# Lists of token numbers spread by transfers, a three-deep gather, and both routing fronts two pairs a step

## The diff under test

The token numbers of a list are cast to 16 bits, stored as rows in DRAM and read back by eight broadcast transfers of 256 KB into the room of the normalized tokens. VectorE compares from there. The splitting of the tokens moves into the front, on GpSimd, into a buffer for all batches. The gather keeps three sets of 0/1 matrices and four pairs of PSUM banks; the early weights are split after its batches 3 and 7. Both fronts take two pairs a step, the search begins at batch 7 in both, the lists' slots are written before the last product, and VectorE adds the last pair's shared output from PSUM.

```diff
+class TokenLists:
+
+
+    BATCHES = 2
+
+    def __init__(self, nc, tag, ctx, room, E, CAP, BG, NG):
+        self.nc, self.BG, self.NG, self.slots = nc, BG, NG, E * CAP
+        self.own = ctx.enter_context(nc.sbuf_tensor(tag + "own", [128, NG, CAP], BF16))
+        self.all = room[:, :, :].rearrange("p t d -> p (t d)").bitcast(BF16).rearrange("p (b n) -> p b n", b=NB)
+        self.rows = nc.dram_tensor(tag + "rows", (NG, 128, CAP), BF16)
+        names = ["named", "stored0", "stored1"] + [f"spread{n}" for n in range(NB // self.BATCHES)]
+        self.s = ctx.enter_context(semaphores(nc, tag, " ".join(names)))
+
+    def name(self, pool, token, g):
+        self.nc.gpsimd.tensor_copy(self.own[:, g, :], token[:, g, :]).then_inc(self.s["named"], 1)
+
+    def spread(self, sp):
+        for g in range(self.NG):
+            sp.wait_ge(self.s["named"], g + 1)
+            sp.dma_start(self.rows.ap()[g, :, :], self.own[:, g, :]).then_inc(self.s[f"stored{g}"], 16)
+        for g in range(self.NG):
+            sp.wait_ge(self.s[f"stored{g}"], 16)
+            for b in range(self.BG * g, self.BG * (g + 1), self.BATCHES):
+                row = bass.AP(tensor=self.rows, offset=b * self.slots, ap=[[0, 128], [1, self.BATCHES * self.slots]])
+                sp.dma_start(self.all[:, b:b + self.BATCHES, :].rearrange("p b n -> p (b n)"), row).then_inc(
+                    self.s[f"spread{b // self.BATCHES}"], 16)
+
+    def await_batch(self, eng, b):
+        eng.wait_ge(self.s[f"spread{b // self.BATCHES}"], 16)
...
-        of_expert = sb("of_expert", [128, NG, E, CAP], BF16)
+        lists = TokenLists(nc, tag + "l_", ctx, front.xn_all, E, CAP, BG, NG)
+        xg_hi, xg_lo = sb("xg_hi", [128, E, NB, CAP], F32R), sb("xg_lo", [128, E, NB, CAP], F32R)
+        xt_hi, xt_lo = (xg[:, 0:E // 2, :, :].rearrange("p e b c -> p (e b c)").rearrange("p (b n) -> p b n", b=NB) for xg in (xg_hi, xg_lo))
+        xs = sb("xs", [128, NB, 2, NH, D], F32R)
 
         with ExitStack() as sub:
-            share_and_route(nc, tag + "s_", sub, x, ident, front, ready, entry, of_expert, E, F, FT, CAP, BG, NG, BQ, NQ)
+            share_and_route(nc, tag + "s_", sub, x, ident, front, ready, entry, lists, xt_hi, xt_lo, xs, E, F, FT, CAP, BG, NG, BQ, NQ)
         with ExitStack() as sub:
-            xg_hi = sub.enter_context(nc.sbuf_tensor(tag + "xg_hi", [128, E, NB, CAP], F32R))
-            xg_lo = sub.enter_context(nc.sbuf_tensor(tag + "xg_lo", [128, E, NB, CAP], F32R))
             weights = ExpertWeights(nc, tag + "w_", sub, wg, wu, wd, F, FT)
             with ExitStack() as inner:
-                gather(nc, tag + "g_", inner, xn_all, of_expert, of_batch, place, xg_hi, xg_lo, weights, E, CAP, BG)
+                gather(nc, tag + "g_", inner, xs, lists, place, xg_hi, xg_lo, weights, E, CAP)
...
-    SOFTMAX, WEIGH, SEARCH = (5, 6, 7) if normed else (8, 9, 10)
+    SOFTMAX, WEIGH, SEARCH = 5, 6, 7
...
-        return [p for p in ((2 * t + 1, 2 * t + 2) if normed else (t + 1,)) if p < PAIRS]
+        return [p for p in ((2 * t + 1, 2 * t + 2) if normed else (2 * t, 2 * t + 1)) if 0 < p < PAIRS]
...
+    @blk.sync
+    def _(sp):
+        lists.spread(sp)
...
-        added = 0
+        def split(p):
+            tiles = of_pair(p)
+            if p >= NORMS and p % 2 == 0:
+                pool.wait_ge(s["xna"], (p - NORMS) // 2 + 1)
+            if p >= NORMS and p % 2 == 1:
+                pool.wait_ge(s["xnp"], (p - NORMS) // 2 + 1)
+            two = slice(TWO * p, TWO * p + TWO)
+            of_two = xn_all[:, tiles, :].rearrange("p (b t) d -> p b t d", t=NH)
+            nc.gpsimd.tensor_copy(xs[:, two, 0, :, :], of_two).then_inc(s["xsh"], 1)
+            pool.wait_ge(s["xsh"], p + 1)
+            nc.gpsimd.tensor_tensor(xs[:, two, 1, :, :], of_two, xs[:, two, 0, :, :].bitcast(F32), ALU.subtract).then_inc(s["xsl"], 1)
+
         for p in range(NORMS, PAIRS, 2):
             deviations(p)
             deviations(p + 1)
             norm(p + 1)
-            if p >= 4:
-                add(added)
-                added += 1
-        for p in range(added, PAIRS - 1):
+        for p in range(PAIRS - 2):
+            for n in range(2 * p, min(2 * p + 2, PAIRS)):
+                split(n)
             add(p)
         for g in range(NG):
             pool.wait_ge(s["placed"], g + 1)
-            nc.gpsimd.tensor_tensor(of_expert[:, g, :, :],
-                                    token[:, g, :].rearrange("p (a c) -> p a c", a=1).broadcast_to([128, E, CAP]),
-                                    owns[:, :].rearrange("p (e a) -> p e a", a=1).broadcast_to([128, E, CAP]), ALU.mult)
-        add(PAIRS - 1)
+            lists.name(pool, token, g)
+        add(PAIRS - 2)
...
-        for t in range(NB + 2):
+        for t in range(NB):
...
+        if STATS < PAIRS:
+            stats(STATS)
...
-            if STATS + t < PAIRS:
-                stats(STATS + t)
+            for p in range(STATS + 2 * t + 1, min(STATS + 2 * t + 3, PAIRS)):
+                stats(p)
             if t >= SEARCH:
                 search(2 * (t - SEARCH))
                 search(2 * (t - SEARCH) + 1)
+        tiles = of_pair(PAIRS - 1)
+        dve.wait_ge(s["y"], NB)
+        nc.vector.tensor_tensor(x[:, tiles, :], x[:, tiles, :], Y[:, :].rearrange("p (t d) -> p t d", t=TILES), ALU.add)
...
-        pe.wait_ge(s["bested"], 1)
-        list_slots(1, best)
-        list_slots(0, token).then_inc(s["listed"], 1)
+            if t == NB - 1:
+                pe.wait_ge(s["bested"], 1)
+                list_slots(1, best)
+                list_slots(0, token).then_inc(s["listed"], 1)
...
-def gather(nc, tag, ctx, xn_all, of_expert, of_batch, place, xg_hi, xg_lo, weights, E, CAP, BG):
-
+def gather(nc, tag, ctx, xs, lists, place, xg_hi, xg_lo, weights, E, CAP):
+
+    SETS, BANKS = 3, 4
     sb = lambda name, shape, dt=F32: ctx.enter_context(nc.sbuf_tensor(tag + name, shape, dt))
     bank = lambda name: ctx.enter_context(nc.psum_tensor(tag + name, [128, 512], F32))
-    xs_hi = [sb(f"xs_hi{u}", [128, NH, D], F32R) for u in range(2)]
-    xs_lo = [sb(f"xs_lo{u}", [128, NH, D], F32R) for u in range(2)]
-    hot = [[sb(f"hot{u}{half}", [128, E * CAP], F32R) for half in range(NH)] for u in range(2)]
-    XH, XL, TK = ([bank(n + str(u)) for u in range(2)] for n in ("XH", "XL", "TK"))
-    s = ctx.enter_context(semaphores(nc, tag, "hi lo listed hot got outh outl"))
+    hot = [[sb(f"hot{u}{half}", [128, E * CAP], F32R) for half in range(NH)] for u in range(SETS)]
+    XH, XL = ([bank(n + str(u)) for u in range(BANKS)] for n in ("XH", "XL"))
+    s = ctx.enter_context(semaphores(nc, tag, "hot got outh outl"))
     blk = ctx.enter_context(nc.Block())
-
     @blk.sync
     def _(sp):
         for e in range(weights.EARLY):
...
 
     @blk.gpsimd
     def _(pool):
-        for b in range(NB):
-            need(pool, s["got"], b - 1)
-            nc.gpsimd.tensor_copy(xs_hi[b % 2][:, :, :], xn_all[:, 2 * b:2 * b + NH, :]).then_inc(s["hi"], 1)
-            pool.wait_ge(s["hi"], b + 1)
-            nc.gpsimd.tensor_tensor(xs_lo[b % 2][:, :, :], xn_all[:, 2 * b:2 * b + NH, :],
-                                    xs_hi[b % 2][:, :, :].bitcast(F32), ALU.subtract).then_inc(s["lo"], 1)
         for e in range(weights.EARLY):
             weights.split_low(pool, e, e)
 
     @blk.scalar
     def _(act):
-        for e in range(weights.EARLY):
-            weights.split_high(act, e, 0)
         for b in range(NB):
             act.wait_ge(s["got"], b + 1)
-            nc.scalar.copy(xg_hi[:, :, b, :], XH[b % 2][:, :].rearrange("p (e c) -> p e c", c=CAP)).then_inc(s["outh"], 1)
-            nc.scalar.copy(xg_lo[:, :, b, :], XL[b % 2][:, :].rearrange("p (e c) -> p e c", c=CAP)).then_inc(s["outl"], 1)
+            nc.scalar.copy(xg_hi[:, :, b, :], XH[b % BANKS][:, :].rearrange("p (e c) -> p e c", c=CAP)).then_inc(s["outh"], 1)
+            nc.scalar.copy(xg_lo[:, :, b, :], XL[b % BANKS][:, :].rearrange("p (e c) -> p e c", c=CAP)).then_inc(s["outl"], 1)
+            if b in (3, 7):
+                weights.split_high(act, b // 4, 0)
 
     @blk.vector
     def _(dve):
         for b in range(NB):
-            dve.wait_ge(s["listed"], b + 1)
-            need(dve, s["got"], b - 1)
+            lists.await_batch(dve, b)
+            need(dve, s["got"], b - SETS + 1)
             for half in range(NH):
-                last = nc.vector.tensor_scalar(hot[b % 2][half][:, :], TK[b % 2][:, :], place[:, half:half + 1], None, ALU.is_equal)
+                last = nc.vector.tensor_scalar(hot[b % SETS][half][:, :], lists.all[:, b, :], place[:, half:half + 1], None, ALU.is_equal)
             last.then_inc(s["hot"], 1)
 
     @blk.tensor
     def _(pe):
-        def tokens_of(b):
-            need(pe, s["hot"], b - 1)
-            nc.tensor.matmul(TK[b % 2][:, :], of_batch[:, b % BG, :], of_expert[:, b // BG, :, :].rearrange("p e c -> p (e c)"),
-                             start=True, stop=True).then_inc(s["listed"], 1)
```

(43 more changed lines are left out.)

## What the kernel has to compute

```python
logits = jnp.einsum('bsd,ed->bse', hidden_states, gate_w)
scores = jax.nn.softmax(logits, axis=-1).transpose(0, 2, 1)
topk_w, topk_idx = jax.lax.top_k(scores, cap)
x_tok = jnp.take_along_axis(hidden_states[:, None, :, :], topk_idx[..., None], axis=2)
g = jnp.einsum('becd,efd->becf', x_tok, Wg)
u = jnp.einsum('becd,efd->becf', x_tok, Wu)
h = jax.nn.gelu(g, approximate=False) * u
eo = jnp.einsum('becf,edf->becd', h, Wd) * topk_w[..., None]
# eo is added at the tokens' places, and a shared expert of the same form, on all tokens, is added too
```

## Where the time went without the edit

| what | value |
|---|---|
| time, median of 3 runs (range) | 1325.88 us (1324.64 to 1326.64) |
| profiled execution: its own time, its span | 1325.88 us, 1324.1 us |
| busy in the span | PE 92%, DVE 68%, ACT 60%, POOL 60% |
| first mixture: first to last `f_s_hid` (start to start) | 321.39 to 368.54 us |
| second mixture: the same | 1124.24 to 1172.12 us |
| second mixture: first comparison `f_g_hot`, experts' first matmul | 1177.36 us, 1206.50 us |
| `f_g_hot` comparison, 512 values from PSUM, median | 0.744 us |
| `f_c_mix` comparison, 256 values from SBUF, median | 0.41 us |
| weight transfer, 128 KB, issue to landing, median | 2.3 us |
| time of two `f_xg` copies, start to start | 0.49 us |

### Its profile

One profiled execution on the slowest core, in us unless ns is written; L12 is line 12 of the kernel. 1 busy time (PEld: TensorE's weight loads), 2 busy tenths in 40 slices (PEclk: granted clock), 3 DMA queues, 4 the chain that ended last, 5 costly groups with the idle time before them and its releaser, 6 DMA issues. The chain is left out here.

```text
span 1324.1 us, 37503 instructions
## 1 busy us (share of the span) xinstructions
PE 1224.1 (92%) x12902; PEld 982.0 (74%) x12906; DVE 903.8 (68%) x2936; ACT 791.5 (60%) x2217; POOL 789.8 (60%) x900
## 2 busy tenths in 40 slices
PE   5999999997989998999999999999999996988996
PEld 3666666665857887788787788887887875866886
DVE  3788788785674466777778777777777773465455
ACT  3889989896554321666667666666666662545320
POOL 4666655654463204878888888888888972154310
PEclk9999999998989998899999999999999998999998
DMA  8000000000002220000000000000000000001202
GB/s 151 21 0 0 0 1 0 0 1 1 1 25 80 86 85 2 2 2 2 0 0 0 0 0 0 0 0 0 0 0 0 0 1 1 1 25 56 84 28 67
DMA packets 31217, 24.05 MB, mean 18 GB/s; under 512 B 3323, under 2 KB 29724, under 8 KB 31132
## 3 DMA queue, kind: packets, MB, share of 16 engines
q1 hardware_dynamic: 28796, 21.39, 6.0%
q10 hardware_dynamic: 2336, 1.57, 0.7%
HBM read 20.47 MB, written 2.49 MB: 17 GB/s over the span
## 5 line engine op out<-in xcount | busy, mean ns | idle before, releaser
L1707 ACT ACTIVATE f_eo_all<-b_S,b_shift 128x256 f32<-128x256 f32 x512 | 237.3, 482 | 197.4 <-DVE b_shift L1771 197.4
L1508 POOL TENSOR_TENSOR f_eo_all<-f_eo_all,b_r_sum 128x512 f32<-128x512 f32 x256 | 261.0, 1041 | 96.7 <-DVE b_r_sum L1778 96.3
L1771 DVE TENSOR_REDUCE b_shift<-b_S 128x2 f32<-128x512 f32 x256 | 158.8, 682 | 52.0 <-PE b_S L1599 52.0
L236 POOL TENSOR_TENSOR a_prob<-a_prob,a_shift 128x256 f32<-128x256 f32 (+1 forms) x128 | 103.3, 828 | 114.3 <-DVE a_shift L522 114.3
L1608 PE MATMUL b_K<-identity,f_eo_all 128*128 128x128 f32 x1024 | 134.4, 277 | 7.3 <-ACT b_v L1694 3.7
L318 PE MATMUL a_K<-identity,a_prob 128*128 128x128 f32 x768 | 120.7, 282 | 8.4 <-DVE a_o L534 7.9
L1608 PEld LDWEIGHTS b_K<-identity,f_eo_all 128*128 128x128 f32 x1024 | 111.1, 140 | 22.6 <-issue 13.0
L1623 PE MATMUL b_K<-f_eo_all,b_v 128*64 128x256 f32 x1024 | 124.6, 385 | 1.8 <-DVE f_eo_all L1783 1.8
L1707 ACT ACTIVATION_READ_ACCUMULATOR f_eo_all<-b_S,b_shift 128x1 f32 x512 | 108.7, 212 | 0.0
L522 DVE CUSTOM_DVE_ANT_0 a_prob<-a_S,a_bias 128x256 f32<-128x256 f32 x256 | 107.5, 420 | 0.0
L1623 PEld LDWEIGHTS b_K<-f_eo_all,b_v 128*64 128x64 f32 x1024 | 68.2, 136 | 50.2 <-issue 20.6
(11 more groups left out here) (239 smaller groups left out, 3242.7 us busy)
## 6 DMA issues: line engine op xcount, KB each, us to landing
f_w_w_in<-wg SPq DMA_DIRECT2D x32, 128.0 KB, 2.3
f_w_w_in<-wu SPq DMA_DIRECT2D x32, 128.0 KB, 2.3
f_w_w_down<-wd SPq DMA_DIRECT2D x32, 128.0 KB, 2.2
out<-tokens SPq DMA_DIRECT2D x1, 2048.0 KB, 8.7
a_bias<-a_bias_by_distance SPq DMA_DIRECT2D x16, 64.0 KB, 4.1
a_bias<-a_bias_by_distance ACTq DMA_DIRECT2D x16, 64.0 KB, 7.1
b_w_in<-b_wqk SPq DMA_DIRECT2D x1, 768.0 KB, 5.2
b_w_in<-b_wv SPq DMA_DIRECT2D x1, 512.0 KB, 6.0
```

The costliest lines, as they stand in the source:

```text
L236: last = nc.gpsimd.tensor_tensor(two, two, shift[:, GH * (g % 2):GH * (g % 2) + 2, t:t + 1].broadcast_to([128, 2, cols.stop - cols.start]) ...
L1508: nc.gpsimd.tensor_tensor(prob[at][:, :, :], prob[at][:, :, :], r, ALU.mult).then_inc(s["scaled"], 1)
L1707: last = nc.scalar.activation(prob[at][:, t, :], S[i][:, N * t:N * t + N], ACT.Exp, bias=shift[:, at, t:t + 1], accum_out=total[:, at, t:t ...
L1771: nc.vector.tensor_reduce(shift[:, at, :], S[i][:, :].rearrange("p (t k) -> p t k", t=NH), AX.X, ALU.max, negate=True).then_inc(s["mx"], 1)
```

## Timing with the edit

New time over old: 0.9863, so faster.

The changed kernel takes 1307.44 us (median of 4 runs, 1305.13 to 1309.81), the kernel before 1325.49 us (median of 4 runs, 1324.64 to 1326.64); the ratio is 0.9863, 95% interval 0.9844 to 0.9883: 18 us faster. The profiled execution took 1307.27 us, its span is 1305.4 us, against 1324.1 us before.

A forecast was written before the change was run, and what follows sets the result against it. The prediction took VectorE's comparisons to bound both gathers. Gathers save 6.2 and 7.1 us, joins 2.5 and 1.3, together 17; the first front loses 2: 1325.9 - 17 + 2 is 1311 us, stated as 1310.5, between 1303.5 and 1317.

The forecast's parts named there:

- A comparison from SBUF was put at 0.6 us: Gather loop: VectorE's comparison of 512 values from SBUF takes an estimated 0.6 us, 1.2 us a batch; ScalarE's copies stay below.
- 0.27 us for 256 more values: Gather comparison: VectorE's time rises from 285 to 420 ns between 128 and 256 values, so 256 more add 0.27 us.
- The gather was put at 22 us: Both gathers: sixteen batches 19.2 us, 22 us with last matmuls, copies and block's end; 6.2 and 7.1 us saved.
- The join, from the last hidden product to the first comparison, was put at 3.9 us: Between front and gather: list transfers hide behind three hidden products, leaving 3.9 us; 2.5 and 1.3 us saved.
- The first front was to lose 2 us by two pairs a step: First mixture's front: two pairs a step while still normalizing, with ScalarE's normalizing in longer steps, lose 2 us.
- The inference from the second front: Second front already takes two pairs a step and needs 47.9 us, the first 47.2, so the new order gains nothing.
- The way in which the time could have ended slower: Both mixtures: delaying broadcast transfers plus GpSimd's splits in the front give 1329 us; slower was given chance 0.04.
- Transfers of 256 KB that delay the first comparison and the weights by 8 us a mixture: Start of both gathers: eight broadcast transfers delay the first comparison and the weights behind them by 8 us each.
- GpSimd's splits in the fronts were to cost 2 us more: Fronts, part of the slower case: GpSimd's splits there delay VectorE by 2 us more.

## Review

### Why the prediction was right, and which of its steps were not

The prediction was 1310.5 us, 1303.5 to 1317, faster; measured were 1307.44 us. It looked for the gain in the gathers and the joins, and there it is. **The main cause is the gathers: from first comparison to the experts' first matmul they took 28.2 and 29.1 us and take 21.1 us each, 15.0 us of the 18.7 us by which the profiled span shrank.** Three findings say how:

- The comparison reads its token numbers from SBUF, and GpSimd splits no tokens beside it. Where nothing held them, comparisons started 0.66 us apart and now start 0.40 us apart. With the source alone put back to PSUM the gathers took 24.8 and 24.3 us and the kernel 1316.6 us; with GpSimd's splits alone put back beside the SBUF source, 25.9 and 26.4 us and 1317.9 us; with both put back, 24.3 and 25.1 us and 1316.6 us. So the two parts pay only together: 3.1 and 3.9 us in the two gathers.
- With both put back the gathers are still 3.9 and 4.1 us shorter than before. What then still differs is the depth of the buffers, the lists' matmul that no longer stands in PE's queue, and the early weights' split, for which ScalarE no longer waits ahead of its first copy. Two deep alone, in the changed kernel, costs 3.2 us in the first gather (24.3 us) and, at equal clock, 3.9 us in the second (23.6 us against the 19.7 us of the run that compares 32-bit values from SBUF); that kernel took 1314.6 us. How the 3.9 and 4.1 us are shared among the three in the old loop was not tried.
- ScalarE's two copies, 0.96 us a batch, are the limit now; they start every 0.48 us without idle time.

The trace of the kernel before shows where most of the 3.9 and 4.1 us stood: between the comparisons of one batch and the next VectorE waited for the lists' matmul, which came behind the gather's own matmuls in PE's queue, 12 times and 5.8 us in both gathers together. One such row, four comparisons with the wait before them:

```profile
389.80 2.73 DVE L1127 TENSOR_SCALAR f_g_hot<-f_g_TK,w_place 128x512 fp32r<-128x512 f32 x4 [0.22 <-PE f_g_TK L1134]
```

**A comparison from SBUF was put at 0.6 us, 1.2 us a batch, and VectorE called the limit: this step failed.** It measured 0.48 us, with 0.40 us from start to start, 0.80 us a batch, and the limit is ScalarE. The error was in the scaling: 0.27 us for 256 more values came from two operations with an input in PSUM, added to a comparison of 256 values that read SBUF. From PSUM, 512 values take 0.74 us; from SBUF 0.48 us, whether 16 or 32 bits wide (with 32-bit values the kernel took 1308.4 us). By the Trainium skill, page "VectorE: DVE Perf Modes", section "What auto-detection actually checks", an instruction with a single source takes a two-port mode if source and destination are both in SBUF and their outermost dimensions are even (or equal); the comparison measured from either place, 0.48 us and 0.74 us, agrees.

**The gather was put at 22 us: right, by two errors that cancel.** The batches were put at 1.2 us and are 0.96 us (copies) for most of the gather. What stands around them was put at 2.8 us and is 21.1 - 16 x 0.96 = 5.8 us: 2.7 us pass before the first copy, 1.0 us is lost between the first copies, as PE runs its first two batches at half the granted clock, two weight splits of 0.5 us stand in ScalarE's queue, and 1.1 us pass behind the last copies. With full clock from the first batch on (comparing 32-bit values from SBUF, at the same pace) the loop took 19.7 us.

**The join, from the last hidden product to the first comparison, was put at 3.9 us, 2.5 and 1.3 us saved:** it measured 4.2 us in both mixtures, 2.2 and 1.05 us saved. The lists do hide behind the last products. With the first front put back to one pair a step, its search ending with the last batch, the join was 7.7 us and the kernel 1311.8 us.

**The first front was to lose 2 us by two pairs a step: this step failed.** It took 46.9 us against 47.2 before. With one pair a step put back, and the search with it, it took 47.4 us; with two pairs a step and no splits in the front, 45.8 us in two runs (one profile each, granted clocks of 0.99 and 1.00). So the order gains 1.4 us where GpSimd does not split in the front (47.2 to 45.8 us) and 0.5 us where it does (47.4 to 46.9 us), and the splits, now in the front, take 1.1 us of it back. The inference from the second front, which had the order and was no quicker, did not carry: that front ran at a mean granted clock of 0.92, the first at 0.99.

**Not foreseen:** 1.9 us gained in the second front and 2.4 us lost behind the second gather. The first is the clock: the profiled run had 1.00 through the second front (45.98 us); the six others profiled had 0.91 to 0.96 and 47.3 to 48.8 us, and the kernel before had 0.92 and 47.88 us. At clocks of 0.91 and 0.92 that front took 48.5 to 48.8 us with the splits in it (three runs) and 47.8 and 48.0 us without (two runs), so the splits cost some 0.7 us there too. Of the 2.4 us, 0.8 us is a longer change of blocks ahead of the last combination, and 1.6 us come behind its first matmul, where the granted clock fell. PE's first matmul of that block, before and after (how many matmuls such a row holds depends on the stretch asked for; the wait in brackets is what counts):

```profile
1283.41 0.84 PE L1408 MATMUL f_c_Y<-f_eo_all,f_c_mix 32*128 32x128 f32 x20 [2.42 <-DVE f_c_mix L1386]
```

```profile
1263.07 21.11 PE L1432 MATMUL f_c_Y<-f_eo_all,f_c_mix 32*128 32x128 f32 x688 [3.20 <-DVE f_c_mix L1410]
```

PE was idle 3.20 us instead of 2.42. The stretches that follow, before and after, with the granted clock third from the end:

```profile
1284.91:1286.41 1.50, 1.50 (x62) 1.50 (x60) 1.50 (x6) 0.00 (x0) 0.00 (x0) 1.00 0.05 11
```

```profile
1264.50:1266.00 1.50, 1.50 (x36) 1.50 (x32) 1.50 (x6) 0.00 (x0) 0.00 (x0) 0.50 0.00 0
```

Thirty-six matmuls instead of 62 in 1.5 us. All six variants have a mean clock of 0.73 in the 6.4 us behind that first matmul, four of them after the same 3.20 us and two after 2.87 us. The length of the idle time alone does not decide it: in the first mixture the kernel before had 2.42 us ahead of its combination and then 0.74, the changed kernel 2.87 us and then 1.00. The code of this block is the same in both kernels; why the change of blocks takes 0.8 us longer, and when the clock falls behind it, stays open.

The way in which the time could have ended slower had two parts. Transfers of 256 KB that delay the first comparison and the weights by 8 us a mixture did not come about: the first comparison waited only for the change of blocks, and ScalarE's weight splits, behind the fourth and eighth batch, started without idle time. GpSimd's splits in the fronts were to cost 2 us more; they cost about 1.1 and 0.7 us.

### What to carry to other kernels

Scale an operation's time only from rows with the same source and destination memories: from PSUM and from SBUF the same comparison differs by 0.26 us in 0.74. Before a VectorE loop is moved to SBUF operands, look at what GpSimd does beside it: one of the two changes without the other may bring nothing. Once the loop is quick, the next engine in line sets the pace (here ScalarE's copies, 0.96 us a batch against PE's 0.91 and VectorE's 0.80), so the depth of its buffers is worth checking too, at equal granted clock: here 3.2 to 3.9 us of a gather of 21 us.

### What the runs showed of the hardware

- VectorE and GpSimd slow each other when the comparison goes from SBUF to SBUF: 0.80 us instead of 0.48 for the comparison, and 0.59 and 0.80 us instead of 0.40 and 0.74 for GpSimd's cast and subtraction. With the source in PSUM they do not: the comparison takes 0.742 us beside the splits and 0.743 us without them. The Trainium skill, page "SBUF — State Buffer", section "Who interferes with whom", says that an operation in a two-port mode contends with GpSimd and one outside of it, with at most one SBUF input, does not; these rows agree.
- A comparison from SBUF that met a longer operation of GpSimd ended only behind it. In each gather of the changed kernel two comparisons took 1.4 and 1.5 us instead of 0.48; they started just behind the two weight splits on GpSimd (1.29 and 1.48 us in the first gather) and ended 0.28 us after them. Beside the same splits no comparison from PSUM took more than 0.752 us.
- In both gathers of the changed kernel the granted clock of PE fell to 0.50 (1.2 GHz) within 1.5 us of the start, after 2.6 us in which PE did nothing, and stayed there for some 3 us; in both gathers of the run that compares 32-bit values, with the same idle time, it stayed at 1.00. The gathers took 21.1 us and 19.7 us. A difference of 1.45 us between two single profiles can be this alone.
- Whether 16-bit or 32-bit values are read from SBUF makes no difference to a comparison whose result is 32 bits wide: 480 and 479 ns in the median.
